# Cross attention in front of an expert block: the stacking of a batch's queries placed behind the first maxima of the batch ahead of it

## The chip, the core and the metric

The kernel runs on one core of one Trainium2 chip. The metric is the device time of one execution in microseconds (us). Each kernel was run several times, and one further execution was recorded by the hardware profiler; its page and its trace are what is quoted below.

## What is computed

The reference takes 16 sequences of 112 tokens with 256 features, and for each a context of 375 tokens. Cut to what matters here:

```
x = x + cross_attention(layernorm(x), ctx)     # 16 heads of 16 features
        scores = (q @ k.T * tau + delta) / sqrt(16)
        softmax(scores) @ v, then the output projection and its bias
x = x + switch_head(layernorm(x))              # 8 heads, 8 experts each, top 2 gates
```

All of it is float32. The change touches the first line alone, the cross attention.

## The kernel before, in words

The program has three stages one after the other: `cross_block` (lines 121 to 818, the cross attention and both layer norms), `attend_block` (the second attention with its expert values) and `output_block` (the expert output products). They pass their results through DRAM. Each stage writes out by hand what every engine does, in order; engines meet only at semaphores.

`cross_block` is a pipeline over the 16 batches. Every engine runs `step(b)` for b from -2 to 17, and a step has 12 units u = 0 to 11. In `step(b)` TensorE forms the transposed scores of batch b (`scores_t`, L718, matmuls at L727), the plain scores of batch b+1 (`scores`, L692, matmuls at L702, which serve to find each row's maximum) and the projections of batch b+2; the output side of batches b-1 and b-2 runs in it too. So a batch's plain scores are formed one step ahead of its transposed scores.

The plain scores of a batch come in eight groups of two heads. VectorE reduces each group to its maxima (L569). After four groups the maxima are transposed by TensorE (L716), rounded to a high part by ScalarE (L406) and completed by VectorE (L509), which gives the tile `a_mx`; it is then written by DMA into extra rows of the stacked queries `qst`, so that the transposed scores come out with the maximum already subtracted. The first four groups are the **first maxima**: `first_maxima` (L362 to L367) issues two small transfers for them from ScalarE's queue, counted by the semaphore `m_in0`, 32 for each batch. The other four are the **second maxima** (L222 to L227), issued from SyncE's queue (SP). `scores_t` of a batch waits for `m_in0` before its first unit (L722 and L723).

Queries and keys must lie stacked, a head's parts in partitions of their own. That is done by SBUF to SBUF transfers from SP's queue: `stack_k` (L190) issues four transfers for each half of the keys into `kst`, and `stack_q` (L213) six for the queries into `qst`, counted by `q_in`. The tiles `kst` and `qst` each have three slots, used by batch number modulo 3. `scores` of a batch waits for all six query transfers before its first group (L696).

SP's order in a step is set by its own `step` (L234): the second maxima of batch b, both key halves and the queries of batch b+2, then `store_x2` (L229), which writes the normed output of batch b-2 to DRAM. A waiting SP issues nothing that stands behind the wait.

ScalarE issues transfers too: `first_maxima` in unit 7, and at the start of the next step the loads of a context (`load_ctx`, L348) and of x, and of expert values (`load_values`, L373). ScalarE's `x2_high` (L420) of a batch waits until the `store_x2` of the batch before it has landed.

Of the kernel before, what the change touches and what calls it, by code (L numbers as in the profile page):

```python
# [58 lines left out]
def spread(ap, axis, n):  # L59

    ap = ap.unsqueeze(axis)
    shape = list(ap.shape)
    shape[axis] = n
    return ap.broadcast_to(shape)
# [20 lines left out]
def load_router(sp, dr, t):  # L85

    sp.dma_start(t["sel_full"][:, :, 0:H * E], dr["sel_v"]).then_inc(t["sel_in"], 16)
    sp.dma_start(t["sel_full"][:, :, H * E:], dr["sel_o"]).then_inc(t["sel_in"], 16)


def load_block(sp, dr, t, i):

    first, offset = i * TB // S, i * TB % S
    n = S - offset
    dst = t["x2r"][:, i % X2_RING].bitcast(F32)
    sp.dma_start(dst[:, :, :, 0:n], dr["x2scr"][first, :, :, :, offset:S]).then_inc(t["x2_in"][i % X2_RING], 16)
    sp.dma_start(dst[:, :, :, n:TB], dr["x2scr"][first + 1, :, :, :, 0:TB - n]).then_inc(t["x2_in"][i % X2_RING], 16)
# [23 lines left out]
def cross_block(nc, t, dr):  # L121
# [5 lines left out]
    with ExitStack() as ctx:  # L127
# [54 lines left out]
        def flat(w):  # L182
            return w[:].rearrange("p k d -> p (k d)")

        def has(b):
            return 0 <= b < B

        @block.sync
        def _(sp):
            def stack_k(b, half):  # L190

                sp.wait_ge(s["k_lo"], 2 * b + half + 1)
                if b >= 3:
                    sp.wait_ge(s["st_sc"], UN * (b - 2))
                else:
                    sp.wait_ge(s[f"zeros{b}"], 2)
                    if half == 0:
                        fixed_rows(b)
                slot = kst[b % 3]
                for j, part in enumerate((kh, kl, kh)):  # L200
                    r = 64 * half + DK * j
                    sp.dma_start(slot[r:r + DK].bitcast(F32), part[:, half].bitcast(F32)).then_inc(s[f"k_in{half}"], 16)
                r = 64 * half + ROW_D
                sp.dma_start(slot[r:r + 2].bitcast(F32), spread(dscr[0:2, b, :], 1, HALF)).then_inc(s[f"k_in{half}"], 16)

            def fixed_rows(b):

                sp.dma_start(kst[b][ROW_M:ROW_M + 4].bitcast(F32), spread(dscr[2:6, 0, :], 1, HALF)).then_inc(s[f"fixed{b}"], 16)
                for half in range(2):
                    r = 64 * half + ROW_D  # L210
                    sp.dma_start(qst[b][r:r + 2, :, S * half:S * half + S].bitcast(F32), spread(dscr[2:4, 0, 0:S], 1, HALF)).then_inc(s[f"fixed{b}"], 16)

            def stack_q(b):  # L213
                sp.wait_ge(s["q_hi"], b + 1)
                sp.wait_ge(s["q_lo"], b + 1)
                slot = qst[b % 3]
                for half in range(2):
                    for j, part in enumerate((qh, qh, ql)):
                        r = 64 * half + DK * j
                        sp.dma_start(slot[r:r + DK, :, S * half:S * half + S].bitcast(F32), part[:, half].bitcast(F32)).then_inc(s["q_in"], 16)  # L220

            def second_maxima(b):  # L222
                sp.wait_ge(s["m_lo"], 2 * b + 2)
                for half in range(2):
                    r = ROW_M + 2 * half
                    sp.dma_start(qst[b % 3][r:r + 2, QUAD:2 * QUAD, S * half:S * half + S].bitcast(F32),
                                 mx[1][2 * QUAD * half:2 * QUAD * half + 2 * QUAD, :].bitcast(F32)).then_inc(s["m_in1"], 16)  # L227

            def store_x2(b):  # L229
                sp.wait_ge(s["x2_hi"], b + 1)  # L230
                sp.wait_ge(s["x2_lo"], b + 1)
                sp.dma_start(dr["x2scr"][b], x2s[:].bitcast(F32)).then_inc(s["x2_out"], 16)

            def step(b):  # L234
                if has(b):
                    second_maxima(b)
                if has(b + 2):
                    stack_k(b + 2, 0)
                    stack_k(b + 2, 1)
                    stack_q(b + 2)  # L240
                if has(b - 2):
                    store_x2(b - 2)

            sp.dma_start(cst[:], dr["ctxT"][0]).then_inc(s["ctx_in"], 16)
            sp.dma_start(flat(w_full["wk"]), dr["wk"]).then_inc(s["wk_in"], 16)
            sp.dma_start(xin[:], dr["x"][0]).then_inc(s["x_in"], 16)
            for o, a in ((d_in, dr["delta"]), (bk[:], dr["bk"]), (bq[:], dr["bq"]), (tau4[:], spread(dr["tau"], 0, 128)),
                         (bv[:], spread(dr["bv"], 0, 128)), (bo[:], spread(dr["bo"], 0, 128))):
                sp.dma_start(o, a).then_inc(s["small_in"], 16)
            for n in ("wq", "wv", "wo"):  # L250
                sp.dma_start(flat(w_full[n]), dr[n]).then_inc(s[n + "_in"], 16)
            sp.wait_ge(s["d_hi"], 1)
            sp.wait_ge(s["d_lo"], 1)
            sp.dma_start(dscr[0], d_hi.bitcast(F32)).then_inc(s["d_out"], 16)
            sp.dma_start(dscr[1], d_lo.bitcast(F32)).then_inc(s["d_out"], 16)
            sp.wait_ge(s["v_ones"], 1)
            sp.dma_start(dscr[2:6, 0, :], vf[0][0:4].rearrange("p c h d -> p (c h d)")[:, 0:SKP]).then_inc(s["d_out"], 16)
            sp.wait_ge(s["d_out"], 48)
            for b in range(-2, B):
                step(b)  # L260
            sp.wait_ge(s["st_sc"], UN * (B - 2))
            sp.wait_ge(s["pv"], 2 * (B - 2))
            sp.wait_ge(s["x2_out"], 16 * (B - 2))
            load_router(sp, dr, t)
            for i in range(X2_RING):
                load_block(sp, dr, t, i)
            for b in range(B, B + 2):
                step(b)
            sp.wait_ge(s["x1_out"], 16 * B)
            sp.wait_ge(s["x2_out"], 16 * B)  # L270
# [1405 lines left out]
```

## Time and profile before

| what | us |
|---|---|
| median of 3 runs | 1207.59 (1207.34 to 1210.08) |
| the profiled execution's own time | 1208.0 |
| its span in the trace | 1206.2 |
| TensorE busy in the span | 1100.2 (91%) |
| VectorE busy | 884.2 (73%) |
| ScalarE busy | 462.6 (38%) |
| GpSimd busy | 194.2 (16%) |

How to read it: PE is TensorE, PEld its weight loads, DVE VectorE, ACT ScalarE, POOL GpSimd, SP SyncE. A q behind an engine (SPq, ACTq) marks its sequencer, which issues transfers: the time of such a row is that of issuing, not of the transfer. L727 is line 727 of the kernel. In square brackets stands how long the engine was idle before the instruction and what ended that. PEclk is TensorE's granted clock as a share of full speed: 1.00 is 2.4 GHz and 0.50 is 1.2 GHz. The busy shares are means over three stages with different limits, so what a change of the first stage is worth has to be read from that stage. The first stage's plain scores begin at 35.74 us and those of its last batch at 333.34 us after the start of the span.

### The profile page before, as it was taken

How to read it: one execution, taken by the hardware profiler on the slowest of the kernel's cores; microseconds unless marked ns; L12 is line 12 of the kernel's file. 1: busy time of each engine (PE TensorE's matmuls, PEld its weight loads, DVE VectorE, ACT ScalarE, POOL GpSimd, SP SyncE). 2: the span in 40 equal slices, each digit the busy share in tenths (PEclk: the TensorE clock that was granted, in tenths of full speed). 3: DMA queues.
4: the chain of work that ended last, by engine and by line, in shares of the span. 5: the costliest groups of instructions: out<-in, count | busy, mean ns of one | idle time of the engine just before them, and what ended most of it. 6: DMA issues, size and time to landing. Idle time of an engine off the chain costs nothing. (4 is left out here: it accounts for less than half of the span.)

```text
span 1206.2 us, 21893 instructions
## 1 busy us (share of the span) xinstructions
PE 1100.2 (91%) x7682; PEld 944.5 (78%) x7682; DVE 884.2 (73%) x1984; ACT 462.6 (38%) x1128; POOL 194.2 (16%) x177
## 2 busy tenths in 40 slices
PE   3688888888876999999999999999889999999998
PEld 3577777777764777888888889999777888888887
DVE  4567767676744789798698755545389999889997
ACT  2144545444541423322222214544443444444443
POOL 4132324232322300000000003434220000000000
PEclk9899999999987999999999999999889999999999
DMA  5777888878717111100100124667485765666753
GB/s 120 130 125 150 134 158 136 152 129 156 114 52 232 42 44 37 49 27 27 57 18 18 52 61 131 179 179 221 116 288 167 235 232 197 232 231 198 237 184 113
DMA packets 169911, 161.63 MB, mean 134 GB/s; under 512 B 61132, under 2 KB 162208, under 8 KB 169824
## 3 DMA queue, kind: packets, MB, share of 16 engines
q1 hardware_dynamic: 156976, 143.97, 46.1%
q10 hardware_dynamic: 12848, 16.53, 5.3%
q8 instruction: 52, 0.85, 0.3%
q14 instruction: 35, 0.29, 0.1%
HBM read 113.71 MB, written 22.53 MB: 113 GB/s over the span
## 5 line engine op out<-in xcount | busy, mean ns | idle before, releaser
L1549 PE MATMUL ps<-c_ow,c_wh 128*128 (+1 forms) x896 | 317.0, 398 | 10.3 <-DVE c_wl L1504 10.2
L1550 PE MATMUL ps<-c_ow,c_wl 128*128 (+1 forms) x896 | 252.3, 282 | 0.0
L1159 DVE SCALAR_TENSOR_TENSOR b_acc<-ps,b_gate,b_acc 128x128 f32<-128x128 f32 x672 | 184.4, 343 | 54.2 <-ACT b_acc L1044 53.4
L1549 PEld LDWEIGHTS ps<-c_ow,c_wh 128*128 128x128 f32 x896 | 170.0, 190 | 51.6 <-issue 8.9
L1488 ACT CAST c_wh<-ps 128x512 fp32r<-128x512 f32 x224 | 131.4, 588 | 188.1 <-DVE ps L1510 150.8
L1291 PE MATMUL ps<-v_hi,b_x2r 128*128 128x512 f32 x560 | 182.9, 397 | 4.1 <-DVE b_acc L1159 4.1
L1550 PEld LDWEIGHTS ps<-c_ow,c_wl 128*128 128x128 f32 x896 | 170.6, 190 | 0.0
L1044 ACT ACTIVATE b_acc<-ps,b_gate 128x128 f32<-128x128 f32 x224 | 80.6, 369 | 230.4 <-PE ps L1291 204.6
L1504 DVE TENSOR_TENSOR c_wl<-ps,c_wh 128x512 fp32r<-128x512 f32 x224 | 153.9, 688 | 18.1 <-ACT c_wh L1488 9.3
L1510 DVE TENSOR_TENSOR ps<-c_cx,c_gb 128x512 f32<-128x512 f32 x224 | 155.1, 715 | 16.1 <-DMA c_gb<-gscr 8.9
L569 DVE TENSOR_REDUCE a_nm<-ps 112x2 f32<-112x750 f32 x128 | 119.7, 935 | 58.8 <-PE ps L702 58.6
L431 ACT ACTIVATE a_pf<-ps 125x448 f32<-125x448 f32 x192 | 101.3, 547 | 73.5 <-PE ps L727 71.1
L1291 PEld LDWEIGHTS ps<-v_hi,b_x2r 128*128 128x128 f32 x560 | 106.0, 189 | 29.4 <-DVE b_acc L1159 5.0
L1291 PE MATMUL ps<-v_lo,b_x2r 128*128 128x512 f32 x280 | 110.8, 396 | 0.0
L1291 PE MATMUL ps<-b_late_hi,b_x2r 128*128 128x512 f32 x336 | 110.4, 395 | 0.0
L727 PE MATMUL ps<-a_qst,a_kst 128*125 128x224 f32 x384 | 84.2, 310 | 22.5 <-DMA a_qst<-a_mx 18.8
L981 POOL TENSOR_TENSOR b_att<-b_att,b_rden 112x896 f32<-112x896 f32 x16 | 27.0, 1685 | 393.4 <-DVE b_rden L1189 393.4
L702 PE MATMUL ps<-a_kst,a_qst 114*112 114x376 f32 x256 | 73.3, 369 | 18.0 <-DVE a_nm L569 16.3
L1308 PE MATMUL ps<-b_x2a,b_qk_hi 128*128 128x224 f32 x512 | 87.2, 274 | 0.0
L727 PEld LDWEIGHTS ps<-a_qst,a_kst 128*125 128x125 f32 x384 | 59.8, 191 | 34.9 <-ACT a_pf L431 29.7
L1308 PEld LDWEIGHTS ps<-b_x2a,b_qk_hi 128*128 128x128 f32 x512 | 77.8, 192 | 0.0
L1291 PEld LDWEIGHTS ps<-b_late_hi,b_x2r 128*128 128x128 f32 x336 | 63.3, 188 | 15.9 <-DVE b_acc L1159 1.3
(155 smaller groups left out, 1643.8 us busy)
## 6 DMA issues: line engine op xcount, KB each, us to landing
c_gb<-gscr SPq DMA_DIRECT2D x56, 1024.0 KB, 5.0
a_kst<-a_kh SPq DMA_DIRECT2D x64, 188.0 KB
c_ow_full<-in_ow SPq DMA_DIRECT2D x8, 1024.0 KB, 7.1
vscr<-b_acc SPq DMA_DIRECT2D x14, 512.0 KB, 2.6
b_vb<-vscr SPq DMA_DIRECT2D x16, 448.0 KB, 4.3
cscr<-b_cs SPq DMA_DIRECT2D x32, 224.0 KB, 2.4
c_cx<-cscr SPq DMA_DIRECT2D x7, 1024.0 KB, 5.7
a_kst<-a_kl SPq DMA_DIRECT2D x32, 188.0 KB
```

Source lines behind the costliest of these rows:

```text
L431: a.activation(pf[n % RING][:], PS[0:KC, 2 + n % 2, 0:4 * S], ACT.Exp).then_inc(s["p"], 1)
L569: v.tensor_reduce(nm[:, n, :, g % QUAD], PS[0:S, 0:2, 0:SK], AX.X, ALU.max, negate=True).then_inc(s["mx"], 1)
L727: m = mm(PS[0:KC, 2 + n % 2, j * 2 * S:(j + 1) * 2 * S], kst[b % 3][:, i, KC * c:KC * c + KC], qst[b % 3][:, i], start=True, stop=True)
L1044: a.activation(acc[i % 2][:, half, h], PS[:, bank(i, n), 0:P], ACT.Copy, scale=gate[:, H * (i - GROUPS[group(i)][0]) + h, e:e + 1]).then_i ...
L1159: v.scalar_tensor_tensor(out=acc[i % 2][:, half, h], in0=PS[:, bank(i, n), k * P:(k + 1) * P], scalar=gate[:, H * (i - GROUPS[group(i)][0] ...
L1291: m = mm(PS[:, bank(i, n)], x2r[:, i % X2_RING, l, k], expert_columns(r, k, h, half * 512), start=(c == 0), stop=(c == 5))
L1308: ins = mm(PS[:, m % 2, 2 * j * S:2 * (j + 1) * S], l[:, k, c], x2a[p % 2][:, r, k], start=(n == 0), stop=(n == 5))
L1488: a.copy(wh[q][:], w[q]).then_inc(s["w_hi"], 1)
L1504: v.tensor_tensor(wl[q][:], w[q], wh[q][:].bitcast(F32), ALU.subtract).then_inc(s["w_lo"], 1)
L1510: v.tensor_tensor(w[q], spread(cx[slot][:, h], 1, 2), gb[odd][:, 2 * q:2 * q + 2], ALU.mult).then_inc(s["w"], 1)
L1549: mm(PS[:, 4 + 2 * slot + i], wh[q][:, e, r], ow[:, he], start=(first and e == 0), stop=False, skip_group_check=True)
L1550: m = mm(PS[:, 4 + 2 * slot + i, 0:D], wl[q][:, e, r], ow[:, he, 0], start=False, stop=False, skip_group_check=True)
```

## The change

In SP's `step`, one wait is added between the stacking of the keys and that of the queries. `m_in0` reaches 32b + 64 when the first maxima of batch b+1 have landed (32 for each of the batches 0 to b+1). From b = -1 to 13 the queries of batch b+2 stand behind it; at b = 14 there are no more queries to stack, and only `store_x2(12)` stands behind it. No instruction changes its place on any engine, and no transfer is added or dropped.

```diff
                 if has(b + 2):
                     stack_k(b + 2, 0)
                     stack_k(b + 2, 1)
+                if has(b + 1):
+                    sp.wait_ge(s["m_in0"], 32 * b + 64)
+                if has(b + 2):
                     stack_q(b + 2)
                 if has(b - 2):
                     store_x2(b - 2)
```

## Rows read from the trace of the kernel before

**Rows 1.** Windows, one step and all fifteen: length, busy PE PEld DVE ACT POOL, PEclk, DMA
```profile
173.60:193.50 19.90, 17.39 (x192) 14.54 (x191) 14.12 (x32) 9.78 (x22) 6.55 (x8) 1.00 0.79 146
35.70:333.30 297.60, 255.12 (x2654) 213.85 (x2654) 206.31 (x453) 137.68 (x309) 91.20 (x111) 0.98 0.80 138
```

**Rows 2.** Tile view of the maxima, a_mx: who waited for it (us, times)
```profile
PE ps L727: 18.8, 15
```

**Rows 3.** Timeline of TensorE in that step: start us, us, instruction, [idle before <-releaser]
```profile
173.62 0.52 PE L702 MATMUL ps<-a_kst,a_qst 114*112 114x376 f32 x2
...
191.85 0.45 PE L727 MATMUL ps<-a_qst,a_kst 128*125 128x224 f32 x2 [1.13 <-DMA a_qst<-a_mx]
...
193.51 0.51 PE L702 MATMUL ps<-a_kst,a_qst 114*112 114x376 f32 x2
```

**Rows 4.** Timeline of SP's queue in that step
```profile
184.49 0.46 SPq L204 DMA_DIRECT2D a_kst<-dscr  x1
185.05 1.19 SPq L220 DMA_DIRECT2D a_qst<-a_qh  x2
186.28 0.59 SPq L220 DMA_DIRECT2D a_qst<-a_ql  x1
186.91 1.39 SPq L220 DMA_DIRECT2D a_qst<-a_qh  x2
188.69 1.53 SPq L220 DMA_DIRECT2D a_qst<-a_ql  x1
190.34 0.52 SPq L232 DMA_DIRECT2D x2scr<-a_x2s  x1
193.38 1.35 SPq L226 DMA_DIRECT2D a_qst<-a_mx  x2
```

**Rows 5.** Timeline of ScalarE and its queue in that step and the next
```profile
185.84 1.33 ACTq L366 DMA_DIRECT2D a_qst<-a_mx  x2
...
192.44 0.35 ACTq L350 DMA_DIRECT2D a_cst<-in_ctxT  x1
...
201.45 0.35 ACT L424 CAST a_x2s<-ps 128x224 fp32r<-128x224 f32 x1
```

**Rows 6.** Source view of the query transfers, L220, window 182 to 196 us: issue to landing
```profile
DMA to landing us min/median/max: 3.6/4.2/4.8
```

**Rows 7.** The same from 100 to 290 us, its issues and landings
```profile
L220 SPq DMA_DIRECT2D a_qst<-a_qh x40: 547/618/1373, 105.6 to 287.9; - x40
DMA to landing us min/median/max: 3.3/4.4/5.1
```

**Rows 8.** Tile view of a_qst over the whole stage: issue to landing
```profile
DMA to landing us min/median/max: 2.2/4.2/6.2
```

**Rows 9.** Windows around three idle gaps of TensorE and one step's short gap (columns as in rows 1)
```profile
50.20:53.10 2.90, 0.02 (x1) 0.02 (x1) 2.20 (x3) 0.00 (x0) 2.28 (x2) 0.75 0.66 102
53.10:61.90 8.80, 8.40 (x32) 7.99 (x33) 2.73 (x5) 3.11 (x7) 0.00 (x0) 0.50 0.64 145
905.30:907.70 2.40, 0.04 (x2) 0.02 (x1) 2.35 (x4) 1.17 (x2) 0.43 (x1) 1.00 0.01 2
907.70:912.00 4.30, 4.30 (x15) 3.69 (x16) 4.23 (x7) 1.75 (x3) 0.00 (x0) 0.60 0.34 104
390.80:396.40 5.60, 2.97 (x13) 2.12 (x12) 4.96 (x19) 3.93 (x9) 1.14 (x2) 1.00 0.75 270
```

**Rows 10.** Timelines of the first batches: TensorE's plain scores and ScalarE's first maxima
```profile
35.74 0.94 PE L702 MATMUL ps<-a_kst,a_qst 114*112 114x376 f32 x2 [1.38 <-DMA a_qst<-a_ql]
...
47.05 1.91 ACTq L366 DMA_DIRECT2D a_qst<-a_mx  x2
...
56.13 0.83 PE L702 MATMUL ps<-a_kst,a_qst 114*112 114x376 f32 x2
```

**Rows 11.** Timelines at the stage's end: SP's store of batch 12, ScalarE's cast after it
```profile
341.98 0.35 SPq L232 DMA_DIRECT2D x2scr<-a_x2s  x1
...
356.44 0.34 ACT L424 CAST a_x2s<-ps 128x224 fp32r<-128x224 f32 x1
```

## The prediction

> **What bounds the kernel now.** I read the windows first, cut from the plain scores of one batch to those of the next. The reader is to see that such a step lasts 19.9 us, that TensorE is busy for 17.39 us of it at full clock, and that the fifteen steps from the first batch's plain scores to the last one's take 297.6 us, 19.84 us each [rows 1]. TensorE's order sets the stage's pace. Next, the tile view of the maxima shows what TensorE waits for: fifteen times for the first maxima, 18.8 us in all [rows 2]. Those waits are what the change can give back, and no more. The timeline of TensorE then shows one of them: it stood idle for 1.13 us until the maxima landed and began the transposed scores at 191.85 us [rows 3]. The plain scores of the following batch began at 193.51 us with no wait before them, so the six query transfers were there in time [rows 3].
>
> The queues tell how much in time. SP issued the six between 185.05 and 190.22 us, directly behind the last key transfer at 184.49 us [rows 4]. ScalarE issued the first maxima in the midst of them, at 185.84 us, and the pair took 6.0 us until TensorE started on it [rows 3, 5]. By the issue to landing view a query transfer of this step takes 3.6 to 4.8 us [rows 6]. The last one was issued at 188.69 us, so it cannot have landed before 192.3 us. The plain scores began at 193.51 us [rows 3], so at the most 1.2 us was to spare.
>
> **The change, part by part.** *The wait removed.* With no query transfers beside them the first maxima should land sooner. No row shows them alone, so I bound it. The second of the pair is issued about half of 1.33 us after the first, at 186.5 us [rows 5]. The fastest query transfer of the whole stage landed 2.2 us after its issue [rows 8], which would give 188.7 us, or 2.9 us from the first issue. At the other end nothing improves: 191.8 us, or 5.9 us. The key transfers ahead of the maxima remain, the last issued only 1.35 us before them [rows 4, 5], so the nearest row is that of a transfer on the same backlog that landed fastest, 3.6 us [rows 6]. That puts the landing at 190.1 us, **4.3 us** after the first issue. TensorE would be ready for it at 191.85 - 1.13 = 190.7 us, so the idle 1.13 us goes. Then the next plain scores could start at 192.4 us.
>
> *The wait added.* SP now stands still until 190.1 us and only then issues the six transfers. An issue takes 618 ns at the median [rows 7]; with some 30 ns between them the sixth starts 5 x 0.65 = **3.25 us** after the first, at 193.4 us. That is already past 192.4 us. Its landing takes 2.2 us at best [rows 8] and 4.4 us at the median of the steady steps [rows 7]. The keys no longer lie directly ahead, which speaks for the low end; but the context load, which ScalarE issued 0.6 us after the transposed scores began, now falls among the six [rows 3, 5], which speaks for the high one. I take **3.0 us**, between the two and nearer the low end. The queries land at 196.4 us, and TensorE, which takes its work in order, stands at the plain scores from 192.4 to 196.4 us: a wait of 4.0 us in the place of one of 1.13 us.
>
> *Why this repeats.* The change closes a loop. From a batch's plain scores to the issue of its first maxima took 185.84 - 173.62 = 12.22 us [rows 3, 5]; that stretch is TensorE's and VectorE's own work, and I find nothing there that the later start would shorten. Then the maxima land (4.3), SP issues (3.25), and the last transfer lands (3.0). The next plain scores can start no sooner than that. The step becomes 12.22 + 4.3 + 3.25 + 3.0 = 22.8 us, against 19.9 us: **2.9 us more**. Fourteen steps have this form, 14 x 2.9 = 41 us. The first one is shorter in front, 47.05 - 35.74 = 11.31 us to the maxima, and took 56.13 - 35.74 = 20.4 us [rows 10]; it becomes 11.31 + 10.55 = 21.9 us, 1.5 us more. Together **42 us**.
>
> *TensorE's clock.* I read three gaps of more than 2 us that began at full clock. After 2.9 us of idleness the clock was at 0.50 for the next 8.8 us, and after 2.4 us it had a mean of 0.60 over 4.3 us; a gap of 2.63 us inside the third window (2.97 us busy of 5.60) left it at 1.00 [rows 9]. A wait of 4.0 us is longer than each. The price of one fall by the second row is (1 - 0.60) x 4.3 = 1.7 us of TensorE's work, by the first up to 8.8 x 0.5 = 4.4 us, by the third nothing. I take 1.7 us, because TensorE is packed with work behind the wait as in the second row, and let it fall in 12 of 15 steps: **20 us**. It falls on the 12.22 us of the loop, since the drop comes with the start of the plain scores.
>
> *What stands behind the wait on SP.* `store_x2` moves from 190.34 to about 194 us; the next cast that needs its landing ran at 201.45 us [rows 4, 5]. The second maxima, issued at 193.38 us [rows 4], move by up to a microsecond, and what they feed by 2.9 us or more. The last wait has no queries behind it: it holds `store_x2(12)`, issued at 341.98 us, by a few us, and the cast that needs it ran at 356.44 us [rows 11]. All three cost nothing; without that cover the last would cost a few us once.
>
> *The sum.* 42 + 20 = 62 us on the profiled execution's 1208.0 us gives **1270 us**. That execution is 0.4 us from the median of 1207.6 us, so nothing is corrected.
>
> **The rivals.** *Full clock.* The gaps leave the clock alone, as the third gap did. Then 1208 + 42 = 1250 us.
>
> *The maxima are no faster.* The key transfers ahead, not the queries, are what they stand behind. Then they still need 5.9 us, the step is 12.22 + 5.9 + 3.25 + 3.0 = 24.4 us and each costs 4.5 us: 14 x 4.5 + 3.1 = 66, with the clock's 20 us 1294 us. For it speaks that the last key transfer was issued 1.35 us before them, against it that four query transfers were issued before the pair was out [rows 4, 5]. The Trainium skill, page "DMA: Bandwidth & Descriptors", section on queues, rings and completion order, has a rule on this side: each DMA engine takes turns between the queues that have work, so that a transfer of ScalarE's queue need not stand behind all of SP's. By that rule the sum is that of this rival, by the rows' 3.6 us the 1270 us above; the 6.0 us that the pair took do not look like taking turns with a few small transfers, but they do not exclude it.
>
> *A longer fall of the clock.* The fall lasts as in the first row of the clock, 4.2 us lost in each of fifteen steps: 1208 + 42 + 63 = 1313 us.
>
> *Faster.* The queries land by 192.4 us, TensorE never waits for them, and up to the 18.8 us of waiting for maxima go: 1189 us. The point that decides is 192.4 us. The most favourable rows give 185.84 + 2.9 + 3.25 + 2.2 = 194.2 us, 1.8 us late. It needs both issue and landing to be faster than any row.
>
> *No effect.* The wait would have to be met when SP arrives at it. SP arrived at 185.05 us and the maxima landed just before 191.85 us, so it is not. Or gain and loss cancel, a step of 19.9 us within 0.25 us, which the same most favourable rows miss: they give 20.6 us.
>
> **How the numbers follow.** Chances: the forecast 0.48, full clock 0.25, maxima no faster 0.12, longer fall 0.08, faster 0.04, no effect 0.03. A measurement of this kernel can tell about 0.3% from no change, 3.6 us. Faster by more than that is 0.04, within it 0.03, slower 0.93. The bounds of the unknown terms run from a step of 20.6 us (plus 0.7 us in each, 1218 us) to one of 12.22 + 5.9 + 3.25 + 4.4 = 25.8 us (plus 5.9 us, 1296 us at full clock, 1316 us with the clock's 20 us). I leave out both extremes, which need every term at its end, and keep full clock with somewhat better terms below and the unimproved maxima above: 1233 to 1303 us.
>
> **What would show it.** Right: TensorE's idle time before L727 for the maxima falls from 18.8 us to a few; a wait of 3 to 5 us for the last query transfer appears before L702 in each step; SP's queue waits about 5 us for the maxima before its query transfers, 15 times; a step lasts 22 to 25 us; the granted clock of the first stage falls below 1.00. The other two stages keep their length. Wrong: plain scores that start with no wait for queries (then the landing was mis-sized), maxima that still take 5.9 us (the second rival), or steps at full clock behind waits of 4 us (the first).

## The result, and the profile after

| | us |
|---|---|
| before, median of 4 runs | 1208.62 (1207.34 to 1210.08) |
| with the change, median of 4 runs | 1298.26 (1294.31 to 1306.96) |
| ratio, 95% interval | 1.0767 (1.0734 to 1.0800) |
| with the change, profiled execution | 1294.31, span 1292.5 |

The kernel is slower by 90 us where 62 us were forecast. The time lies in the first stage. Its plain scores ran from 36.00 to 423.29 us, 387.3 us where they took 297.6 us [rows 1]; what follows took 1292.5 - 423.3 = 869.2 us, and before 1206.2 - 333.3 = 872.9 us. Windows of the profile after, with the columns of [rows 1]: all fifteen steps, then one step's wait and the two pieces behind it.

```profile
36.00:423.30 387.30, 288.71 (x2655) 237.79 (x2655) 207.70 (x454) 139.79 (x311) 90.85 (x111) 0.87 0.57 107
...
211.00:215.30 4.30, 0.00 (x0) 0.03 (x1) 0.61 (x1) 0.80 (x2) 0.00 (x0) 0.94 0.93 267
...
215.30:222.20 6.90, 6.89 (x68) 5.96 (x69) 2.20 (x3) 1.46 (x4) 0.00 (x0) 0.54 0.80 112
222.20:230.30 8.10, 6.79 (x57) 5.39 (x59) 6.51 (x17) 3.62 (x9) 4.21 (x6) 1.00 0.29 50
```

In the first of the three pieces TensorE does nothing for 4.3 us. In the next 6.9 us it is busy throughout, at a mean clock of 0.54, which is close to its lower level of 1.2 GHz; then it is back at 2.4 GHz. Over the stage the clock is 0.87 where it was 0.98.

The step that begins with this wait, in the timelines of TensorE, of SP's queue and of ScalarE's queue (start us, us, instruction):

```profile
215.31 0.94 PE L705 MATMUL ps<-a_kst,a_qst 114*112 114x376 f32 x2 [4.40 <-DMA a_qst<-a_ql]
...
242.80 0.94 PE L705 MATMUL ps<-a_kst,a_qst 114*112 114x376 f32 x2 [4.94 <-DMA a_qst<-a_ql]
```
```profile
228.83 0.46 SPq L204 DMA_DIRECT2D a_kst<-dscr  x1
234.60 1.19 SPq L220 DMA_DIRECT2D a_qst<-a_qh  x2
235.83 0.60 SPq L220 DMA_DIRECT2D a_qst<-a_ql  x1
236.47 1.24 SPq L220 DMA_DIRECT2D a_qst<-a_qh  x2
238.10 0.56 SPq L220 DMA_DIRECT2D a_qst<-a_ql  x1
```
```profile
230.23 1.33 ACTq L369 DMA_DIRECT2D a_qst<-a_mx  x2
...
236.60 0.37 ACTq L353 DMA_DIRECT2D a_cst<-in_ctxT  x1
237.01 0.44 ACTq L357 DMA_DIRECT2D a_xin<-in_x  x1
237.90 0.61 ACTq L379 DMA_DIRECT2D v_lo_full<-in_vw  x1
```

The loop can be read off as four links. Plain scores to the issue of the first maxima: 230.23 - 215.31 = 14.92 us. From there to the first query transfer, that is, until the maxima have landed: 234.60 - 230.23 = 4.37 us. From the first query transfer to the last: 3.50 us. From the last to the next plain scores: 4.70 us. Together 27.5 us. The three loads of ScalarE's queue fall among and just before the last query transfers.

What waited for what: the tile view of the maxima, the row of the plain scores in the page's list of groups, and the waits of SP's queue in the stage (us, times, longest).

```profile
  PE ps L730: 3.4, 3
```
```profile
L705 PE MATMUL ps<-a_kst,a_qst 114*112 114x376 f32 x256 | 80.0, 398 | 81.0 <-DMA a_qst<-a_ql 54.1
```
```profile
SPq L220 <- DMA a_qst<-a_mx: 79.5, 15, 5.7
...
SPq L232 <- DMA a_qst<-a_mx: 3.5, 1, 3.5
```

TensorE's wait for the maxima has gone from 18.8 us [rows 2] to 3.4 us. In its place it waits for queries ahead of the plain scores: in each of the fifteen steps these began 0.2 to 0.3 us after the last query transfer had landed in the trace. SP stands at the new wait fifteen times, 5.3 us each, and once more in front of the store.

### The profile page after: what moved, and what is told of

Read it like the earlier page. It is cut to its first block and busy times, and to the rows that moved or that the text cites. A ratio compares the mean times of both kernels' runs of the same rounds, so it can differ in the third digit from the quotient of the medians.

```text
span 1292.5 us, 21893 instructions
## 1 busy us (share of the span) xinstructions
PE 1129.8 (87%) x7682; PEld 964.4 (75%) x7682; DVE 884.7 (68%) x1984; ACT 463.9 (36%) x1128; POOL 194.0 (15%) x177
## 5 line engine op out<-in xcount | busy, mean ns | idle before, releaser
L705 PE MATMUL ps<-a_kst,a_qst 114*112 114x376 f32 x256 | 80.0, 398 | 81.0 <-DMA a_qst<-a_ql 54.1
L705 PEld LDWEIGHTS ps<-a_kst,a_qst 114*112 114x112 f32 x256 | 41.4, 204 | 91.9 <-issue 63.9
L730 PE MATMUL ps<-a_qst,a_kst 128*125 128x224 f32 x384 | 87.3, 319 | 7.1 <-DMA a_qst<-a_mx 3.4
L730 PEld LDWEIGHTS ps<-a_qst,a_kst 128*125 128x125 f32 x384 | 62.7, 200 | 19.7 <-ACT a_pf L434 13.8
```

Source lines behind the costliest of these rows:

```text
L705: m = mm(PS[0:S, half, 0:SKP], qst[b % 3][0:ROWS_S, g, S * half:S * half + S], kst[b % 3][0:ROWS_S, g], start=True, stop=True)
L730: m = mm(PS[0:KC, 2 + n % 2, j * 2 * S:(j + 1) * 2 * S], kst[b % 3][:, i, KC * c:KC * c + KC], qst[b % 3][:, i], start=True, stop=True)
```

## The experiments

In the table each kernel's step is split into the four links of above: the means, over the fifteen steps, of the differences between the starts that the timelines show for plain scores, first maxima, first and last query transfer. All in us.

| kernel | scores to maxima issued | to first query issued | to last query issued | to next scores | step |
|---|---|---|---|---|---|
| before | 12.15 | -0.64 | 3.52 | 4.82 | 19.84 |
| the change | 13.85 | 4.61 | 3.22 | 4.13 | 25.82 |
| fill_the_wait | 12.18 | 4.60 | 3.23 | 4.38 | 24.38 |
| late_loads | 13.64 | 4.59 | 3.18 | 2.53 | 23.94 |
| fill_and_late_loads | 12.21 | 4.51 | 3.23 | 3.04 | 22.99 |
| keys_behind_wait | 13.92 | 4.96 | 3.28 | 7.53 | 29.69 |
| wait_for_computed | 11.99 | 0.07 | 3.85 | 3.83 | 19.73 |
| computed_early_delta | 12.07 | 0.02 | 3.89 | 3.65 | 19.63 |

**Is it the wait, or what stands behind it?** The wait is moved behind the queries.

```diff
                 if has(b + 2):
+                    stack_q(b + 2)
                 if has(b + 1):
                     sp.wait_ge(s["m_in0"], 32 * b + 64)
-                if has(b + 2):
-                    stack_q(b + 2)
```

> The same wait of SP, but behind the six query transfers and ahead of the store of batch b-2. Theory (the cost comes from the queries being issued late, so that plain scores, maxima and queries form a loop): the queries are as early as before, TensorE keeps its 15 waits of about 1.1 us for the maxima and has none for queries, steps of 19.8 us, 1208 us within 4 us. Rival (SP standing still is itself the cost, through the store, the second maxima and the next keys): some part of the 90 us stays, over 1220 us.

1206.48 us, ratio 1.0013 (0.9992 to 1.0035): no difference from before. SP still stands still, now at the store, though less long than with the change (29.2 us in all against 79.5 + 3.5 us), as its queue's waits show:

```profile
SPq L232 <- DMA a_qst<-a_mx: 29.2, 12, 3.5
```

So a wait of this length costs nothing through the store, the second maxima and the next keys. The longer one of the change was not tried behind the queries; but there each step's plain scores start on the landing of the last query, so that the 90 us come from the queries being late.

**Is it the landing that closes the loop?** SP waits for the maxima being computed.

```diff
-                    sp.wait_ge(s["m_in0"], 32 * b + 64)
+                    sp.wait_ge(s["m_lo"], 2 * b + 3)
```

> The wait is for the first maxima being computed (VectorE's semaphore m_lo at 2b+3) and no longer for their landing: SP then issues the queries at the same moment as ScalarE issues the maxima, some 0.8 us later than before and 5 us earlier than with the change. Theory: the loop is shorter by the landing of 4.35 us and has slack again; the last query transfer goes out near 189.3 us of the step shown and lands near 193 us, at or just after the moment when TensorE asks for it, steps of 19.5 to 20.3 us, 1203 to 1215 us, clock at full. Rival (any wait that puts the queries behind something of the batch ahead closes the loop): steps over 21 us, above 1225 us.

1203.0 us, ratio 0.9981 (0.9960 to 1.0002). The loop without the landing has slack: of the fifteen steps only the last one's plain scores wait for a query, 0.46 us. A gain over the kernel before is not shown, since the interval reaches 1. The time expected was just met, at the lower end of 1203 to 1215 us.

**How much is the clock?** Unused matmuls keep TensorE busy in the wait.

```diff
+                if g == 0 and b:
+                    pe.wait_ge(s["mx"], 8 * b)
+                    for _ in range(14):
+                        mm(PS[:, 0], w_hi["wk"][:, 0, 0:128], flat(w_hi["wk"]), start=True, stop=True)
                 if g == 0:
                     pe.wait_ge(s["k_in0"], 64 * b + 64)
```

> The change, and 14 matmuls of 128x512 whose result nobody uses in front of each batch's plain scores (from batch 1 on), in the time in which TensorE waits for queries; at full clock they take about 14 x 0.23 = 3.2 us of a wait of 4 to 5 us. Theory (the low clock after each wait stretches the way from plain scores to maxima from 12.2 to 13.9 us): the granted clock of the stage stays near 1.00, that way is 12.2 us again, steps of 24.1 us, 1298 - 15 x 1.7 = 1272 us. Rival (the clock is not what stretches it, other engines are): no change, 1298 us, or some us more for the work added.

1279.41 us, ratio 1.0615 (1.0575 to 1.0656). The window over its fifteen steps:

```profile
35.90:401.50 365.60, 309.79 (x2864) 252.86 (x2864) 207.97 (x454) 138.69 (x311) 90.83 (x111) 0.98 0.61 114
```

The clock is at 0.98 again, and the first link at 12.18 us, as before the change, though more work was done. The low clock thus costs 13.85 - 12.18 = 1.67 us a step, 25 us in all. The last link grew by 0.25 us a step, so the fifteen steps became 387.3 - 365.6 = 21.7 us shorter; the median of the kernel fell by 19 us, 7 us less than expected.

**How much are ScalarE's loads?** They are issued in unit 2, behind TensorE's wait.

```diff
-                    if u == 0 and has(b + 3):
+                    if u == 2 and has(b + 3):
                         load_ctx(b + 3)
                         load_x(b + 3)
...
-                    if u == 1 and has(b + 1):
+                    if u == 2 and has(b + 1):
                         load_values(b + 1)
```

> The change, and the loads of a context, of x and of expert values are issued by ScalarE in unit 2 and no longer in units 0 and 1, so behind TensorE's wait for the queries. Theory (these loads share the DMA engines with the six query transfers and delay the last one): its issue to landing falls from about 4.1 to 3 us or less, steps shorter by 1.0 to 1.5 us, 1276 to 1283 us. Rival (the landing of the queries is as long without them): 1298 us within 5 us.

1265.55 us, ratio 1.0503 (1.0463 to 1.0544): a larger gain than the 1276 to 1283 us expected. Issue to landing of the query transfers (source view of L220), first of the change from 100 to 380 us, then of this kernel from 90 to 370 us:

```profile
DMA to landing us min/median/max: 2.2/3.6/5.1
```
```profile
DMA to landing us min/median/max: 2.2/2.2/2.9
```

Without the loads beside them nearly all transfers land in 2.2 us, the fastest time that the stage showed before [rows 8]. The last link falls by 1.60 us, the step by 1.88 us.

**Do the links add up?** Both edits at once.

```diff
-                    if u == 0 and has(b + 3):
+                    if u == 2 and has(b + 3):
                         load_ctx(b + 3)
...
+                    for _ in range(14):
+                        mm(PS[:, 0], w_hi["wk"][:, 0, 0:128], flat(w_hi["wk"]), start=True, stop=True)
```

> The change with both earlier edits at once: 14 unused matmuls in the wait for queries, and the loads of ScalarE's queue in unit 2. Theory (the step is the sum of its links: plain scores to maxima 12.2 at full clock, landing 4.6, issue 3.2, landing 2.3 without the loads, 0.25 to the start): 22.5 us a step, 15 x 2.7 = 40 us over the kernel before, 1246 us. Rival (the two edits take away the same time, so that they don't add): 1262 to 1266 us as with late loads alone.

1255.77 us, ratio 1.0422 (1.0386 to 1.0459). They add in part: the step falls by 2.83 us, where the two alone took 1.44 and 1.88 us, and the 1246 us expected are not reached. The wait had become shorter than the unused matmuls: the same view from 90 to 360 us, who waited for the queries and their landing, now reads

```profile
  PE ps L709: 0.3, 1
...
DMA to landing us min/median/max: 2.2/2.2/3.3
```

In this stretch TensorE waits for a query once, 0.3 us. The matmuls themselves hold the scores up: the last link is 3.04 us where late_loads has 2.53 us, the half microsecond a step that is missing. 22.5 us as the sum of the links is therefore not measured, only bounded by 22.99 us from above.

**What holds the maxima for 4.6 us?** The second half of the keys goes behind the wait too.

```diff
                     stack_k(b + 2, 0)
-                    stack_k(b + 2, 1)
                 if has(b + 1):
                     sp.wait_ge(s["m_in0"], 32 * b + 64)
                 if has(b + 2):
+                    stack_k(b + 2, 1)
                     stack_q(b + 2)
```

> The change, with the wait one place earlier: the second half of the keys stands behind it too, so that the first maxima have neither key nor query transfers of that half step in front of them. Theory (of the 5.85 us that the maxima took before, 2.4 us are their own as in the last batch, about 1.5 us are the queries' and about 1.9 us the key transfers'): the maxima land 2.4 to 2.7 us after their issue where the change has 4.6 us; the step gets longer all the same, by four more issues behind the wait, to 26 to 28 us, 1300 to 1330 us. Rival (the key transfers don't hold the maxima up): they still land 4.3 us or more after their issue.

1355.36 us, ratio 1.1242 (1.1195 to 1.1289). One step of it in the timelines of ScalarE's and SP's queues:

```profile
260.22 1.33 ACTq L369 DMA_DIRECT2D a_qst<-a_mx  x2
```
```profile
262.66 0.55 SPq L202 DMA_DIRECT2D a_kst<-a_kh  x1
```

SP, which waits for the landing, goes on 2.44 us after the issue. (The table's 4.96 us for this kernel go on to the first query and hold four key issues as well.) So of the 5.9 us that the maxima took before [rows 3, 5], by the differences between the kernels, 2.4 us are their own, 2.2 us are due to the key transfers (4.6 - 2.4) and 1.3 us to the queries (5.9 - 4.6). The time missed the expected 1300 to 1330 us, as the last link takes 7.5 us with the queries issued right behind keys.

**Can the maxima be had sooner?** The delta rows of the second half of the keys are issued with the first half, once on top of wait_for_computed and once on the kernel before.

```diff
+                if half == 0:
+                    stack_delta(b, slot, 0)
+                    if b:
+                        sp.wait_ge(s["k_in1"], 64 * b)
+                    stack_delta(b, slot, 1)
+
+            def stack_delta(b, slot, half):
                 r = 64 * half + ROW_D
                 sp.dma_start(slot[r:r + 2].bitcast(F32), spread(dscr[0:2, b, :], 1, HALF)).then_inc(s[f"k_in{half}"], 16)
```

> The kernel with the wait for the computed maxima, and the small key transfer of the second half (the rows of delta, known long before) issued behind the first half of the keys, 8 us earlier, so that it no longer stands directly ahead of the first maxima. Theory (what the maxima wait for is the tail of the key transfers on the DMA engines that they share): the maxima land 0.7 us or more sooner, 4.3 to 4.8 us after their issue; TensorE's remaining 0.6 us of waiting goes; 15 x 0.6 = 9 us less than with the computed wait alone, 1192 to 1198 us. Rival (bytes ahead count, and this transfer is the smallest of the four): within 3 us of the computed wait alone, 1200 to 1206 us.

> The kernel before, with the same earlier issue of the delta rows and no added wait. Theory (as for the run with the computed wait): the maxima land 0.7 us sooner than 5.85 us, 10 us less, 1194 to 1200 us. Rival (the smallest of the four transfers doesn't matter, or the queries take its place ahead of the maxima): 1203 to 1209 us.

1203.26 us, ratio 0.9980 (0.9959 to 1.0001), and 1204.11 us, ratio 0.9991 (0.9971 to 1.0010): both rivals' times held. In the first TensorE did wait less for the maxima, yet the step stayed. The tile views of the maxima (a_mx) and of the copy that TensorE transposes (a_nmd) say why, by who waited; first wait_for_computed, then computed_early_delta.

```profile
  PE ps L730: 12.1, 12
```
```profile
  PE ps L719: 2.7, 6
```
```profile
  PE ps L737: 7.1, 10
```
```profile
  PE ps L726: 7.4, 12
```

The wait of TensorE's matmuls for the first maxima falls by 5.0 us, from 12.1 to 7.1 us. Their wait for VectorE's copy of the second maxima, right behind it, grows by 4.7 us, from 2.7 to 7.4 us. In both, 0.75 us of the latter lies at the stage's end, behind the fifteen steps.

**Can that wait be covered?** The key products of unit 0 go ahead of the transpose, in three kernels: computed_early_delta, wait_for_computed, and the kernel before.

```diff
-                    if u == 0 and has(b):
-                        max_transpose(b, 1)
                     if u == 0 and has(b + 2):
                         k_project(b + 2, 0)
+                    if u == 0 and has(b):
+                        max_transpose(b, 1)
```

> The run with the computed wait and the early delta rows, where the maxima no longer hold TensorE but a step still takes 19.7 us; now TensorE forms the six key products of unit 0 (1.3 us) ahead of the transpose of the second maxima. Theory (what took the place of the wait for the first maxima is TensorE's wait for VectorE's copy of the second maxima, 0.5 to 0.8 us a step at L719): that wait is covered by the key products, steps of 19.0 to 19.3 us, 15 x 0.5 = 7 us less, 1194 to 1199 us. Rival (the step's 19.7 us are set elsewhere, or VectorE then waits for what comes later): 1200 to 1206 us.

> The computed wait alone with the same reordering. Theory: of the 0.6 us on average that TensorE waits for the first maxima and the 0.2 to 0.5 us that it then waits for VectorE only the second part goes, 3 to 6 us less than with the computed wait alone, 1197 to 1202 us. Rival: no difference from the computed wait alone, 1200 to 1206 us.

> The kernel before with the same reordering and no wait. Theory (there the wait for the first maxima covers VectorE's copy, so that covering it again is worth nothing): 1206 us within 3 us. Rival (the reordering is good or bad by itself): below 1201 or above 1211 us.

1213.48, 1215.8 and 1219.78 us, ratios 1.0045 (1.0026 to 1.0064), 1.0075 (1.0047 to 1.0102) and 1.0094 (1.0067 to 1.0122): slower, all three, by 0.5 to 0.9%. So all three theories fell, and of the rivals' times only that of before_reordered held (the reordering is bad by itself). The first one's tile view of a_nmd and the source view of VectorE's reductions (who waited for them), beside the latter of computed_early_delta:

```profile
  PE ps L726: 0.7, 1
```
```profile
  PEld ps L712: 36.3, 47
  PE ps L712: 27.0, 47
```
```profile
  PEld ps L712: 21.9, 35
  PE ps L712: 14.8, 34
```

The wait at the transpose is gone from the fifteen steps (7.4 to 0.7 us, at the stage's end), but the matmuls of the plain scores now wait 27.0 us for VectorE's reductions where it was 14.8 us, and their weight loads 36.3 us where it was 21.9 us. VectorE's order has the low part of the second maxima ahead of the first reduction of the step, so a later transpose would make both late; that this is the cause is argued from the order and not shown.

## Why the prediction was right, and where it was off

**The mechanism is shown.** Late queries, not SP's standing still, make the kernel slower (wait_behind_queries); the loop runs through the landing of the maxima (wait_for_computed takes that link out and the loss goes); and with the change each step's plain scores start 0.2 to 0.3 us after the landing of the last query, which closes it.

**The sizes, link by link, against the forecast.** The way from plain scores to maxima was put at 12.22 us without the clock's cost and took 12.18 with the clock held up (fill_the_wait); the landing of the maxima was put at 4.3 us and took 4.6; the issue of the six at 3.25 and took 3.22. Two terms were clearly too small. *The landing of the last query*, put at 3.0 us, took 4.13 us up to the scores, 1.1 us more a step, 17 us in all. I chose near the low end because no keys lie directly ahead. I had named the loads as what speaks for the high end, and late_loads shows that they are worth 1.6 us. Part of the term, 0.25 us, lies between the landing of the last transfer in the trace and TensorE's start, for which the sum had no place. *The clock*, put at 20 us, cost 25 us: 1.67 us on the mean of all fifteen steps, where 1.7 us in 12 of them had been forecast [rows 9]. That the two prices agree is in part luck. The 1.7 us came from a fall in another stage; here the clock fell behind all fifteen waits, to means between 0.50 and 0.78 over the 7 us from the start of the plain scores. The fall of the step shown above took (1 - 0.54) x 6.9 = 3.2 us of TensorE's work, and one of the mildest, in the window below, (1 - 0.78) x 7 = 1.5 us:

```profile
136.62:143.62 7.00, 7.00 (x77) 5.88 (x78) 3.35 (x5) 1.78 (x4) 0.00 (x0) 0.78 0.72 120
```

The maxima's 0.3 us add 5 us. 17 + 5 + 5 = 27 us is nearly all of the 28 us that the forecast lacks.

**The full-clock rival** fell in the profile after (0.87) and fill_the_wait gives its price. **The longer fall** was priced at 63 us for the clock; it cost 25 us.

**The maxima no faster.** They came 1.3 us sooner without the queries, so this rival fell too. Its 1294 us lies nearer to the 1298 us measured than the forecast does, but by chance: the time that the forecast lacks lies mainly in the last query's landing, and only 5 us of it in the maxima. The Trainium skill, page "DMA: Bandwidth & Descriptors", section on queues, rings and completion order, says that each DMA engine takes turns between the queues for which it has work. A rough estimate by that rule would have a 7 KB pair on its own queue little touched by another queue. The runs show otherwise: 2.4 us alone, 4.6 us with keys ahead on SP's queue, 5.9 us with keys and queries. Whether the engines took turns here no run shows.

**The price of the faster rival was wrong.** I put up to 18.8 us on TensorE's waits for the maxima. wait_for_computed and computed_early_delta took 6.7 and 11.7 us of these away, and the step fell from 19.84 to 19.73 and 19.63 us only, 1.7 and 3.2 us over the fifteen. The matmuls' wait for VectorE's copy, which was 0.8 us before, all of it at the stage's end, took part of their place, with 2.7 and 7.4 us. So the wait that the change was to remove had hidden another one. What sets the remaining 19.7 us is not settled. The reordering took TensorE's wait for the copy away and lengthened its wait for VectorE's reductions, which fits a bound that runs through VectorE's reductions, but no run shortened those.

## What to carry to other kernels

Before a transfer is made to wait for another, add up the loop that the wait closes: from the consumer of the late transfer back to the producer of the event, each link with its row. A slack of 1.2 us cannot carry a delay of 5 us, whatever the event's own waiter gains. If order is wanted, wait for the event that makes the first transfer ready to be issued, not for its landing. And read what an engine would wait for next before a wait is priced as a gain: the idle time behind one releaser can belong to two.

## What the runs showed of the hardware

A query transfer of 56 KB from SBUF to SBUF landed in 2.2 us at the median with ScalarE's loads issued later (late_loads), and in 3.6 us with loads issued among and just before the last ones (the change). A small pair of 3.5 KB transfers took 2.4 us with no key or query transfer just ahead and 4.6 us behind a half of the keys on the other queue. TensorE began the plain scores 0.25 us on the mean after the last query's landing in the trace of the change. With waits of 2.4 to 5.4 us in its steps its clock fell from a mean of 0.98 to 0.87, and the way from plain scores to maxima grew by 1.67 us a step; filling the wait with unused matmuls brought the clock back to 0.98 and that way to 12.18 us.
